# A gated linear attention and mixture of experts kernel on one core: gate bias by GpSimd, span decays in two products, other places for the register reads and for a table load

**Profile.** One profiled execution on the slowest core, in us unless ns is written; L12 is line 12 of the kernel. 1 busy time (PEld: TensorE's weight loads), 2 busy tenths in 40 slices (PEclk: granted clock), 3 DMA queues, 4 the chain that ended last, 5 costly groups with the idle time before them and its releaser, 6 DMA issues.

```text
span 516.3 us, 11676 instructions
## 1 busy us (share of the span) xinstructions
PE 392.3 (76%) x3037; PEld 273.5 (53%) x3037; DVE 336.9 (65%) x806; ACT 278.4 (54%) x608; POOL 290.0 (56%) x328
## 2 busy tenths in 40 slices
PE   0533247757898989989898989999898989886642
PEld 0422222322676676757666676667576766653321
DVE  8996787667664646556574746566565746456985
ACT  0756235442647484655657474755557474744342
POOL 5638877774416455371836455472727364566972
PEclk9955555688899999999999999999999999998965
DMA  5877111332201111111111111111110110004537
GB/s 155 254 194 102 37 55 53 102 116 79 59 17 32 43 37 43 32 44 39 38 37 37 38 38 47 29 44 36 38 48 28 48 33 27 22 23 148 192 105 222
DMA packets 49853, 35.77 MB, mean 69 GB/s; under 512 B 6729, under 2 KB 45266, under 8 KB 49794
## 3 DMA queue, kind: packets, MB, share of 16 engines
q1 hardware_dynamic: 44834, 24.77, 18.5%
q0 software_dynamic: 4960, 10.27, 6.5%
HBM read 16.87 MB, written 18.14 MB: 68 GB/s over the span
## 4 chain that ended last, share of the span: by engine, by line
PE 55%; issue 13%; DVE 9%; POOL 9%; ACT 8%; SPq 5%; DMA 1%; ACTq 0%; POOLq 0%; DVEq 0%
PE y_ps L1221 16%; PE state_ps L1151 9%; PE h_ps L1211 4%; POOL slots L417 3%; PE h_ps L1213 3%; PE h_ps L1212 3%; PE turn_ps L1194 3%; SPq L267 2%; ACT L522 2%; SPq L268 2%; PE misc_ps L1088 2%; PE misc_ps L1089 2%; PE misc_ps L1090 2%; PE misc_ps L1160 2%; PE misc_ps L1128 2%
## 5 line engine op out<-in xcount | busy, mean ns | idle before, releaser
L437 POOL DMA_INDIRECT mixed<-silu,slot x91 | 89.4, 982 | 155.7 <-DVE silu L956 143.0
L1221 PE MATMUL y_ps<-w_sb,h_act 128*128 x728 | 102.4, 284 | 7.3 <-ACT h_act L560 7.2
L1221 PEld LDWEIGHTS y_ps<-w_sb,h_act 128*128 128x128 f32 x728 | 89.2, 193 | 10.5 <-issue 8.8
L946 DVE SCALAR_TENSOR_TENSOR mix<-y_ps,slot,ya 128x128 f32<-128x128 f32 x91 | 31.9, 350 | 87.1 <-ACT ya L565 87.1
L417 POOL DMA_INDIRECT slots<-row,place_u x64 | 64.5, 1008 | 30.8 <-issue 19.0
L560 ACT ACTIVATE h_act<-h_ps 128x512 f32<-128x512 f32 x91 | 54.4, 598 | 48.8 <-PE h_ps L1213 48.7
L1211 PE MATMUL h_ps<-slot_t,w_hi 128*128 128x128 f16 x364 | 71.5, 221 | 3.5 <-issue 1.6
L1151 PE MATMUL state_ps<-kv,tri 128*128 128x512 f32 x120 | 67.2, 643 | 7.7 <-DVE qs L887 6.4
L499 ACT ACTIVATE proj<-misc_ps 128x448 f32<-128x448 f32 x64 | 34.5, 541 | 70.6 <-PE misc_ps L1128 69.0
L1213 PE MATMUL h_ps<-slot_t,w_lo 128*128 128x128 f16 x364 | 71.0, 219 | 0.0
L1212 PE MATMUL h_ps<-slot_t,w_hi 128*128 128x128 f16 x364 | 70.9, 219 | 0.0
(11 more groups left out here) (270 smaller groups left out, 788.7 us busy)
## 6 DMA issues: line engine op xcount, KB each, us to landing
slot<-slots SPq DMA_DIRECT2D x91, 65.5 KB, 1.9
xs<-in_L_attn_inputs_dram SPq DMA_DIRECT2D x32, 128.0 KB, 2.6
out_dram<-xs SPq DMA_DIRECT2D x32, 128.0 KB, 2.0
slots<-pad SPq DMA_DIRECT2D x55, 65.5 KB, 2.7
back<-mixed SPq DMA_DIRECT2D x7, 256.0 KB, 3.0
mixed<-silu,slot POOLq DMA_INDIRECT x91, 2.3
w_raw<-in_L_ffn_w_dram SPq DMA_DIRECT2D x1, 1024.0 KB, 6.8
w_sb<-in_L_ffn_w_dram SPq DMA_DIRECT2D x2, 512.0 KB, 8.9
```

Source lines behind the costliest of these rows:

```text
L437: pool.indirect_dma_start(mixed[:, :], bass.IndirectOffsetOnAxis(slot[u % RING][:, TOKEN:TOKEN + 1].bitcast(U32), 0), silu[u // 2 % SILU][ ...
L1221: m = pe.matmul(y_ps[u % 2][:, i * P:(i + 1) * P], h_act[u % 3][:, (2 * i + f) * P:(2 * i + f + 1) * P], w2_sb[f][:, bass.ds(experts[u][i] ...
```

**Timings so far.**

- median of 3 runs: 518.1 us
- profiled execution: 518.75 us
- its span, from the first to the last instruction: 516.3 us
- mean granted TensorE clock: 0.893
- busy: PE, PEld: 392.3, 273.5 us
- busy: DVE, ACT, POOL: 336.9, 278.4, 290.0 us
- instructions: 11676

**Task.**

```python
xn = _layernorm(x, axis=-1)
q, k, v = xn @ Wq, xn @ Wk * SCALE, xn @ Wv          # 16 heads, 4 wide for q and k, 8 wide for v
kg = xn @ Wg1 @ Wg2
gate = silu(xn @ Wg + bg)
log_gate = log_sigmoid(kg) / 16.0
o = scan over tokens: state = state * exp(log_gate) + k outer v;  out = q . state
s = (gate * head_norm(o)) @ Wo
logits = xn @ router_w.T;  two best of 8 experts, weights = softmax of the two logits
g = silu(sum over the two of weight * (gelu(xn @ w1[e]) @ w2[e]))
return x + s * g
```

**Modification.** The change has five parts.

1. **Gate bias.** The product L1128 of each of the 64 projected tiles is gone, with the vector cut of the bias and the two DMAs behind it. The bias is loaded by one DMA to all 128 partitions, and `add_bias(b)` adds it to the gate columns of a whole block in SBUF (128x512): VectorE for blocks 0 to 2, GpSimd for blocks 3 to 15. The gate's tanh waits for it. GpSimd does block k + 1 at place 7 of step k, behind the second `outer`; block 15 at place 6 of step 14, ahead of `key_decay`. `gate_tanh` goes from place 0 to place 2.
2. **Spans.** `decay` makes the spans in two products of 128 columns of weights in place of four of 64.
3. **Expert numbers.** At places 0, 6 and 7 `read_experts` stands between `up` and `down`, at place 1 behind `states`, at places 2 to 5 behind `down` as before.
4. **Turning.** The `turn_slots` of place 1 is issued at place 0, behind `up`.
5. **Table.** The load of the exponentials' table stands at place 6 directly behind the gelu, ahead of `weigh_first` (L565).

```diff
-                             (bg_row[:, :], bg.rearrange("(a n) -> a n", a=1))):
+                             (bg_all[:, :], bg.rearrange("(a n) -> a n", a=1).broadcast_to([P, P]))):
...
-            sp.wait_ge(bg_split, 2)
-            sp.dma_start(bg_two[0:1, :], bg_hi[:, :]).then_inc(bias_ready, 16)
-            sp.dma_start(bg_two[1:2, :], bg_lo[:, :]).then_inc(bias_ready, 16)
...
+        def add_bias(eng, b):
+            wait(eng, proj_copied, 4 * b + 4)
+            wait(eng, bg_added, b)
+            z = proj[b % 2][:, :, CO:CO + P]
+            eng.tensor_tensor(z, z, bg_all[:, :].rearrange("p (a n) -> p a n", a=1).broadcast_to([P, TILES, P]),
+                              ALU.add).then_inc(bg_added, 1)
...
+                    if k == FAR and e == 6:
+                        add_bias(pool, k + 1)
                     if LENT <= k < blocks and e == 6:
                         key_decay(pool, k)
                         query_decay(pool, k)
                         outer(pool, k, 0)
                     if LENT <= k < blocks and e == 7:
                         outer(pool, k, 1)
+                    if LENT <= k < FAR and e == 7:
+                        add_bias(pool, k + 1)
...
             def exponentials(m, b, n):
-                act.preload_act_table_set("natural_log_exp_and_others")
...
             def gate_tanh(b):
-                wait(act, proj_copied, 4 * b + 4)
+                wait(act, bg_added, b + 1)
...
                     if units(k, e, 0) is not None:
                         gelu(units(k, e, 0))
+                    if e == 6 and k < FAR:
+                        act.preload_act_table_set("natural_log_exp_and_others")
                     if units(k, e, -1) is not None:
                         weigh_first(units(k, e, -1))
...
-                    if e == 0:
+                    if k == 1 and e == 0:
+                        gate_tanh(0)
+                    if 1 <= k and e == 2:
                         gate_tanh(k)
...
             def gate_silu(b):
+                wait(dve, bg_added, b + 1)
                 wait(dve, gate_t_done, b + 1)
...
-                    if e == 3:
+                    if k == 1 and e == 0:
+                        gate_silu(0)
+                    if 1 <= k <= LENT and e == 0:
+                        add_bias(dve, k)
+                    if 1 <= k and e == 3:
                         gate_silu(k)
...
-                three(dst[:, 0:CR], xt[n][:, 0, c], xt[n][:, 1, c], wall_hi[:, 0:CR], wall_lo[:, 0:CR], stop=False)
-                pe.matmul(dst[:, CO:CO + P], ones_two[:, :], bg_two[:, :], start=False, stop=True).then_inc(proj_done, 1)
+                three(dst[:, 0:CR], xt[n][:, 0, c], xt[n][:, 1, c], wall_hi[:, 0:CR], wall_lo[:, 0:CR]).then_inc(proj_done, 1)
...
-                for s in range(2):
-                    dst = misc_ps[0][s * KW:(s + 1) * KW, TILES * KW:TILES * KW + 1]
-                    pe.matmul(dst, log_g[:, s, :], late_half[:, :], start=True, stop=False)
-                    i = pe.matmul(dst, log_g[:, 2 + s, :], early_half[:, :], start=False, stop=True)
-                i.then_inc(decay_done, 1)
+
+                dst = misc_ps[0][:, TILES * KW:TILES * KW + 1]
+                pe.matmul(dst, log_g[:, 0:2, :].rearrange("p t k -> p (t k)"), late_half[:, :], start=True, stop=False)
+                pe.matmul(dst, log_g[:, 2:4, :].rearrange("p t k -> p (t k)"), early_half[:, :], start=False,
+                          stop=True).then_inc(decay_done, 1)
...
-                    if u is not None and u % 2 == 0:
+                    if u is not None and u % 2 == 0 and e != 1:
                         turn_slots(u // 2)
                     if units(k, e, 0) is not None:
                         up(units(k, e, 0))
+                    u = units(k, 1, 3)
+                    if u is not None and u % 2 == 0 and e == 0:
+
+                        turn_slots(u // 2)
                     if 2 <= k and e == 7:
                         out_proj(k - 2, misc_ps[1])
+                    if units(k, e, 1) is not None and e in (0, 6, 7):
+                        read_experts(units(k, e, 1))
                     if units(k, e, -1) is not None:
                         down(units(k, e, -1))
-                    if units(k, e, 1) is not None:
+                    if units(k, e, 1) is not None and e in (2, 3, 4, 5):
                         read_experts(units(k, e, 1))
...
                         states(k - 1, n, state_ps, 4 * (k - 1) + n)
+                    if units(k, e, 1) is not None and e == 1:
+                        read_experts(units(k, e, 1))
```

25 lines of the change are left out of this document (12 added, 13 removed).

**Estimate beforehand.** TensorE and a wait chain over ScalarE's exponentials bound each step; afterwards TensorE's sequencer would. From 518.75 us: 21.3 for ten periods plus 0.9 and 2.3, less 1.6 and 0.3, gave 496.2; predicted median 495.5, range 489 to 506.

**Effect.** Run time went down by 4.0%.

The changed kernel takes 497.42 us (median of four executions, 496.21 to 500.34); the kernel before, run beside it, 518.45 us. The ratio is 0.9595, with a 95% interval of 0.9568 to 0.9621: 21 us less. The profiled execution took 496.21 us, 22.5 less than the profiled one before; its span is 494.3 us, 22.0 less.

The account below looks back on a forecast made before the run.

Parts of the forecast that it names:

- Place 0 and 1: From a step's first `down` to place 1's project: 4.2 us, 2.3 less, as two idle gaps and other waits go.
- Gate bias: Each projected tile saves 0.25 us of TensorE without its bias product, 1.0 a step; GpSimd's adds cost nothing.
- Places 2 to 5: Faster array meets the reads behind `down`: 0.6 us more waiting, 0.3 at place 2, 0.2 at 4, 0.1 at 5.
- Place 6 and T1: T1, next step's first `down`, waits for the expert number 6.9 to 7.1 us after `up` of place 6; period 26.6.
- The moved table: Place 6, ScalarE: table comes sooner, but the exponential waits for `negative_abs`; 0.1 us later, so it brings nothing.
- Spans: Two span products with twice the weight columns cost about as much as four: 0.0 us, give or take 0.15.
- The front part: VectorE's three early adds lose 0.3 us (0 to 1.5), against 0.9 gained in the rest of steps 2 and 3.
- The end: Block 15's tanh waits for the last `send_back` and GpSimd's 1.26 us add, beginning 1.6 us later.
- the first: Rival: reads only move, sequencer gets no lead at place 6; period 27.3 or 27.8, say 505 us; chance 0.17.
- The second: Rival: the last unit's gelu stays last before the step's first `down`; period 26.0 or 25.6, say 490 us; chance 0.14.
- The third: Rival: something else holds the period, the slots' ring or GpSimd's list; 518 us; chance 0.04.
- the fourth: Rival: three reads in series ahead of `down` of units 5 to 7; period 29.9, 530 us; chance 0.05.

Follow-up runs that it names:

- reads_behind_down: Changed kernel with the expert numbers read behind `down` at every place again; 509.49 us.
- bias_by_product: Changed kernel with the gate bias as a TensorE product again, no adds, the gate's tanh at place 0; 497.12 us.
- bias_on_vector: Changed kernel with every bias add on VectorE, at place 6 ahead of `add_second` (block 15 at place 5 of step 14); 493.65 us.
- table_behind_weighing: Changed kernel with the exponentials' table loaded behind the weighing of place 6 again; 499.32 us.
- bias_change_alone: Kernel before with only the gate bias part: adds in place of the bias product, tanh at place 2; 507.84 us.
- kg_neg_first: Changed kernel with `negative_abs` of place 6 moved ahead of `add_second`; 503.53 us.
- four_span_products: Changed kernel with the span sums in four narrow products again; 497.67 us.
- read_without_check: Changed kernel with the expert numbers loaded without the bounds check of the value; 601.46 us.

**Why the prediction was right, and where it was not.**

The predicted time was 495.5 us, the measured 497.42; the sum for the profiled execution was 496.2 and that execution took 496.21. That the last two agree so closely is luck. The terms missed by 1.1 us and less in both directions:

| | predicted gain | measured gain |
|---|---|---|
| ten periods | 21.3 | 22.02 |
| up to T1 of step 4 | 0.6 | -0.46 |
| behind T1 of step 14 | 0.7 | 0.44 |
| outside the span | 0 | 0.54 |
| sum | 22.6 | 22.54 |

The last row but one is the time of an execution less its span: 2.45 us before, 1.91 after. The steps one by one:

- **Place 0 and 1**: predicted 4.2 us from T1 to the project, measured 4.10. The idle times of the earlier trace rows are gone. Right, and reads_behind_down shows that it is the reads: with them back both gaps are back.
- **Gate bias**: `up` 0.19 us behind the last product, as predicted. The prediction carried the four of 0.25 a period to T1 in full. bias_by_product shows that beside the other parts only 0.32 of that arrives; alone it is 1.3. The term is mis-sized as the worth of this part. The product costs 0.47 where the add collides with nothing (bias_on_vector), and the collision takes 0.15 of it; that the rest is lost because the sequencer, once it is last, is not held up by the whole of what the array takes, fits the gaps at T1 but was not tested by itself.
- **Places 2 to 5**: 0.6 us lost to waiting for issue was predicted, 0.3 of it at place 2. Lost were 0.6, but all of it at place 2: from `down` to the state product pass 1.6 us (mean of ten) where before it were 1.0. The trace puts the wait down to VectorE, whose silu is held by the row of GpSimd operations; with a shorter row or a short silu there remain 0.31 and 0.29 of waiting for issue (bias_on_vector, table_behind_weighing), so the sequencer's 0.3 at place 2 were right and the hold adds some 0.2. The 0.3 predicted for places 4 and 5 did not come. That the sum is 0.6 is luck. The prediction had cost the adds on GpSimd at nothing, since GpSimd itself had time; it did not ask who else uses what the add uses. bias_on_vector puts a number on it: 0.15 us a period, 1.5 in ten. The add alone does not do it: bias_change_alone has it and a silu of 0.78 us.
- **Place 6 and T1**: `up` of place 6 was to end 19.5 us behind T1; it starts 18.87 behind it and ends 19.5. `down` was to start 0.6 us after it, by the lead of about 17 products; it is 0.56, and the read of place 6 starts at 314.7, with `up`'s 12 products still to run and little else. The path from there to T1 is 7.1, as predicted. T1 waits for the expert number, shown by the gap of 0.62 behind the gelu. kg_neg_first excludes the gelu as the last. The period is 26.53, predicted 26.6.
- **The moved table**: L533 waits for `negative_abs`, as predicted, by these rows of ScalarE:

```profile
316.33 1.28 ACT L590 ACT_TABLE_LOAD   x1
...
319.07 0.42 ACT L533 ACTIVATE kg_neg<-kg_neg 128x256 f32<-128x256 f32 x1 [0.47 <-DVE kg_neg L747]
```

  That it brings nothing was almost right: without it the gelu is last again, by a hair, at 0.04 us a period. But two effects stand behind the small number, a gelu some 0.5 us sooner and the long silu, and the prediction had neither as a price of the table.
- **Spans**: 0.0 predicted, 0.06 a period measured.
- **The front part**: this is the term that was mis-sized. Predicted was the mark 0.6 us sooner than before; it came 0.46 later. The cover that was named, the slots, did not hold: the attention of step 2 ended at 131.97 (128.66 before) and took over as the last, as TensorE's row shows:

```profile
132.12 0.35 PE L1104 MATMUL misc_ps<-wall_hi,xt 128*128 128x448 f16 x1 [1.39 <-DVE o L888]
```

  The bound of 1.5 for this loss was too low as well, as the clock most likely adds to what the adds cost: the first `up` is 2.0 late. The changed kernel's executions spread over 4.1 us, the kernel before's over 1.8. The median of the changed kernel lies 1.2 us over its profiled execution; the prediction had taken it to be 0.65 under it, and these two make the 1.9 us between 495.5 and 497.42. Whether the spread arises in the front, as in four_span_products, or at the end, no trace shows.
- **The end**: the tanh of block 15 waits for GpSimd's add, as these rows of GpSimd and ScalarE show. Without the wait it comes 1.7 us sooner behind the mark in bias_by_product and 1.3 in bias_on_vector; 1.6 had been predicted. The end of the kernel follows by 1.7 in the one and not at all in the other, so what the wait costs in time is not settled.

```profile
446.11 1.28 POOL L325 TENSOR_TENSOR proj<-proj,bg_all 128x512 f32<-128x512 f32 x1
...
447.42 0.63 ACT L544 ACTIVATE gate_t<-proj 128x512 f32<-128x512 f32 x1 [1.80 <-POOL proj L325]
```

Of the rivals, the first (the reads only moved) would have shown idle time of over 1 us ahead of `down` at places 5 to 7; it is 0.56 and 0.22. The second needed a gap of 0.12 at T1. That gap appears in table_behind_weighing, so the gelu was only 0.5 us from being last. The third is excluded by the period, which moved by 2.2 us, and the fourth by the rows that exclude the first.

**What to carry to other kernels.**

When two engines' paths to the same instruction are within a microsecond, an edit's worth depends on which of them is last: the same bias edit gave 1.3 us a period alone and 0.3 beside the others, so look at the gap between the last producer's end and the consumer's start before crediting it. Work put on an engine with idle time is not free if another engine can be held by it, as VectorE's silu is by GpSimd's row here: check what that other engine runs in the same stretch. And where a register load feeds addresses, give it its bounds: the assertion that they cost once replaces one at every use.

**What the runs showed of the hardware that was not expected.**

- **VectorE held by GpSimd.** The silu's product, with both inputs in SBUF, takes 0.41 us alone and 2.93 or 3.20 when it starts under three GpSimd operations in a row; over the kernel 59.6 us in place of 22.6 (bias_change_alone, with the same adds on GpSimd). The Trainium skill ("SBUF — State Buffer", Who interferes with whom) says that a VectorE instruction with two SBUF inputs contends with a GpSimd one that reads SBUF, and that the ports they share are an exclusive lock. The trace agrees that one of the two waits, and adds that the end of one GpSimd operation need not let VectorE in. In each step from 4 to 13 of the kernels (read_without_check aside, where the silu of place 1 does not meet `gate_out`) it is one of two cases. Where `gate_out` starts 0.02 to 0.03 us behind the send ahead of it, the silu is held until 0.29 us behind the end of the whole row, be it of two operations (1.7 to 2.1 us) or of three (2.6 to 3.3). Where `gate_out` starts 0.45 behind the send, having waited for the head norm, the silu gets through after one (0.6 to 0.8 us), though the same operations follow without a pause. Why the short wait makes this difference was not tested.
- **Price of an assertion**: some 0.08 us of TensorE's sequencer each (an estimate from 1274 more of them and 104 us).
- **The clock in the front part** differs between executions of the same list (0.86, 0.64 and 0.57 from 118 to 130 us), and with it, most likely, the mark of step 4 by up to 3 us. Products added in the waits took 4.2 us from one kernel and narrowed its spread, and gained nothing in two others.

The fastest kernel of the study is bias_on_vector, 493.65 us.
